# Low parts of the projected values: subtraction of the high parts on TensorE, copy on ScalarE

**Trace summary.** One profiled execution on the slowest core, in us unless ns is written; L12 is line 12 of the kernel. 1 busy time (PEld: TensorE's weight loads), 2 busy tenths in 40 slices (PEclk: granted clock), 3 DMA queues, 4 the chain that ended last, 5 costly groups with the idle time before them and its releaser, 6 DMA issues. The chain is left out here.

```text
span 2090.1 us, 59210 instructions
## 1 busy us (share of the span) xinstructions
PE 1781.6 (85%) x24267; PEld 1223.2 (59%) x24326; DVE 1735.8 (83%) x2331; ACT 1344.0 (64%) x1933; POOL 852.4 (41%) x842
## 2 busy tenths in 40 slices
PE   3799999999999999999999999999952169888885
PEld 2567667666766667676667667677731034444442
DVE  6699999999999999999989999999964956565564
ACT  5478778877877887787778778877763422222222
POOL 5024323723462263338225523731242016665665
PEclk9999999999999999999999999999975579999998
DMA  5313324553544355255425434443422545555674
GB/s 186 109 46 84 112 56 86 123 134 61 125 120 108 72 124 138 54 113 132 119 63 128 118 86 86 117 106 78 84 51 87 161 146 164 169 182 189 206 234 159
DMA packets 205999, 246.28 MB, mean 118 GB/s; under 512 B 93669, under 2 KB 134629, under 8 KB 205729
## 3 DMA queue, kind: packets, MB, share of 16 engines
q1 hardware_dynamic: 165904, 146.43, 25.9%
q0 software_dynamic: 37952, 95.47, 17.9%
q10 hardware_dynamic: 1872, 0.55, 0.1%
HBM read 137.66 MB, written 70.79 MB: 100 GB/s over the span
## 5 line engine op out<-in xcount | busy, mean ns | idle before, releaser
L877 DVE TENSOR_TENSOR a_p_low<-a_p 128x1024 f16<-128x1024 f32 (+1 forms) x896 | 1095.9, 1249 | 90.3 <-ACT a_p L707 80.6
L707 ACT ACTIVATE a_p<-ps_s 128x1024 f32<-128x1024 f32 (+1 forms) x896 | 860.4, 966 | 286.4 <-PE ps_s L504 276.3
L504 PE MATMUL ps_s<-a_q_stack,a_k_stack 96*128 96x512 f16 (+1 forms) x1664 | 513.1, 383 | 12.9 <-ACT a_p L707 11.8
L630 PE MATMUL ps_o<-a_v,a_p 128*128 128x65 f16 (+1 forms) x6656 | 447.0, 194 | 45.0 <-ACT a_o_sums L735 22.3
L630 PE MATMUL ps_o<-a_v,a_p_low 128*128 128x65 f16 (+1 forms) x6656 | 446.8, 194 | 1.5 <-issue 1.4
L630 PEld LDWEIGHTS ps_o<-a_v,a_p 128*128 128x128 bf16 (+1 forms) x6656 | 351.2, 98 | 144.9 <-DVE a_p_low L877 54.8
L541 PEld LDWEIGHTS ps_p<-wkv,a_ctx 128*128 128x128 f16 x4992 | 321.2, 98 | 140.7 <-DVE a_v L892 35.0
L541 PE MATMUL ps_p<-wkv,a_ctx 128*128 128x128 f16 x4992 | 364.8, 220 | 26.1 <-DVE a_v L892 25.2
L523 PE MATMUL ps_p<-a_ctx,wkv 128*128 128x384 f16 (+2 forms) x1536 | 350.6, 335 | 0.0
L630 PEld LDWEIGHTS ps_o<-a_v,a_p_low 128*128 128x128 f16 (+1 forms) x6656 | 317.3, 98 | 2.1 <-issue 2.1
L1957 PE MATMUL f_ph<-wi_parts,f_xt 128*128 x852 | 198.9, 384 | 44.1 <-DVE f_xt L2024 42.9
(11 more groups left out here) (242 smaller groups left out, 2041.7 us busy)
## 6 DMA issues: line engine op xcount, KB each, us to landing
a_k_stack<-a_k_parts SPq DMA_DIRECT2D x378, 80.0 KB, 2.1
d_ys<-f_y SPq DMA_DIRECT2D x71, 256.0 KB
a_ctx_raw<-in_ctx_dram POOLq DMA_DIRECT2D x64, 192.0 KB, 3.5
a_q_stack<-d_q_t SPq DMA_DIRECT2D x96, 128.0 KB, 4.1
a_xm<-in_x_dram SPq DMA_DIRECT2D x8, 1024.0 KB, 6.0
a_ctx_raw<-in_ctx_dram POOLq DMA_DIRECT2D x32, 256.0 KB, 3.5
d_q_t<-a_q_parts SPq DMA_DIRECT2D x32, 256.0 KB, 2.9
d_q_full<-a_xm SPq DMA_DIRECT2D x32, 256.0 KB, 2.8
```

What stands on the lines that cost most here:

```text
L504: mm = pe.matmul(t["ps_s"][s % 2][0:r, n * N:(n + 1) * N], t["k_stack"][v % 2][0:TERMS * DH, j, kt * P:kt * P + r], t["q_stack"][v % 2][0: ...
L630: mm = pe.matmul(t["ps_o"][:, q * VC:(q + 1) * VC], part[0:r, n * N + q * P:n * N + (q + 1) * P], val, start=(g == 0 and n == 0 and low == ...
L707: act.activation(t["p"][s % NP][0:r, 0:len(tiles) * N], t["ps_s"][s % 2][0:r, 0:len(tiles) * N], ACT.Exp, scale=float(DH) ** -0.5 / WSCALE ...
L877: dve.tensor_tensor(t["p_low"][s % NP][0:r, 0:n], full, high, ALU.subtract).then_inc(lows, 1)
```

**Old kernel.**

| what | before |
|---|---|
| median of 3 runs | 2098.51 us (2098.44 to 2099.7) |
| the profiled execution | 2091.83 us |
| its span | 2090.1 us |
| TensorE matmul busy | 1781.6 us (85%) |
| VectorE busy | 1735.8 us (83%) |
| ScalarE busy | 1344.0 us (64%) |
| GpSimd busy | 852.4 us (41%) |

**Task.**

```python
def _L0_xattn_ref(x, cond, wq, bq, wkv, bkv, wp, bp):      # B, N, C = 8, 512, 512; M = 1601; H = 16, Dh = 32
    q = _qdq(x) @ _qdq(wq).T + bq                          # int8 fake quantisation, per row
    kv = cond @ wkv.T + bkv
    k, v = jnp.split(kv, 2, axis=-1)
    ...
    attn = jax.nn.softmax(jnp.einsum('bnhd,bmhd->bhnm', q, k) * scale, axis=-1)
    o = jnp.einsum('bhnm,bmhd->bnhd', attn, v).reshape(B, N, C)
    out = _qdq(o) @ _qdq(wp).T + bp
    return out

x = x + _L0_xattn_ref(_layernorm(x, axis=-1), ctx_2048, ...)
x = x + _L0_ffn_ref(_layernorm(x, axis=-1), ...)           # 8 experts, 2 for each token, SiLU gate
```

**Modification.** From unit 1 on, the value ranges take another way to their low part. After ScalarE has copied the high part (f16) out of the bank, TensorE multiplies that high part with minus the identity and adds the product to the same bank, three slots after the range's last matmul. One slot later ScalarE copies what is left in the bank as the low part and frees the bank; VectorE has no part in it. Unit 0 and all keys keep the old way (`CUT_KINDS` holds only `"v"`). For the accumulation, only the first matmul of a value range carries the start flag. The range holds its bank for five slots after its end, where it was three. The plan moves the query quantisation and projection of later batch rows three slots ahead, and lets a side job take a bank only where the coming ranges still find one (`room_left`).

```diff
+CUT = 3
+HOLD = 6
+CUT_KINDS = ("v",)
...
+def is_cut(job):
+    return job[0] in CUT_KINDS and job[1] >= 1
...
-                    self.put(name, b, m, at + d + (36 + 12 * m if main else 21 + m))
+                    self.put(name, b, m, at + d + (33 + 12 * m if main else 21 + m))
             for kb in range(NBLK):
-                self.put("q_project", b, kb, at + (85 + 6 * kb if main else FIRST_QUERIES[kb]))
+                self.put("q_project", b, kb, at + (82 + 6 * kb if main else FIRST_QUERIES[kb]))
...
             self.put(job[0] + "_ends", job[1], job[2], s + 1)
+            if is_cut(job):
+                self.put(job[0] + "_cut", job[1], job[2], s + CUT)
+                self.put(job[0] + "_rest", job[1], job[2], s + CUT + 1)
...
+        def room_left(s):
+            after = sorted(free_from)[1:] + [s + 4]
+            for at in [at for at in starts if s < at <= s + 12]:
+                after.sort()
+                if after[0] > at:
+                    return False
+                after[0] = at + HOLD
+            return True
...
-                    start(job, self.end[job] + (3 if inside else 2))
+                    start(job, self.end[job] + (CUT + 2 if is_cut(job) else 3 if inside else 2))
...
-            while waiting and min(free_from) <= s and (not inside or alone_until <= s):
+            while waiting and min(free_from) <= s and (not inside or alone_until <= s and room_left(s)):
...
                 mm = pe.matmul(bank(job)[:, n * P:(n + 1) * P], t["ctx"][:, x_part, c, kt * P:(kt + 1) * P],
-                               t["wkv"][:, w_part, c, c0:c0 + P], start=(m == 0), stop=(m == TERMS * CC - 1))
+                               t["wkv"][:, w_part, c, c0:c0 + P], start=(n == 0 and m == 0), stop=(m == TERMS * CC - 1),
+                               skip_group_check=True)
...
+            def cut_highs(job):
+                kind, u, r = job
+                pe.wait_ge(highs, high_of(kind, u, r))
+                if job == cut_jobs[0]:
+                    pe.wait_ge(negated, 1)
...
+                    high = t["v"][u % 2][:, tiles[0]:tiles[-1] + 1, :, :].rearrange("p t h c -> p (t h) c")[:, :, 0:DH]
+                    mm = pe.matmul(bank(job)[:, 0:len(tiles) * P], t["minus"][:, :], high, start=False, stop=True,
+                                   skip_group_check=True)
+                mm.then_inc(cut, 1)
...
                 if LAG <= s < LAST + LAG:
                     do_values(s - LAG)
+                for kind in ("k", "v"):
+                    for u, r in plan.at(kind + "_cut", s):
+                        cut_highs((kind, u, r))
...
+            def rest(job):
+                kind, u, r = job
+                tiles, a, e = RANGE_TILES[r], KEY_CUTS[r], KEY_CUTS[r + 1]
+                act.wait_ge(cut, cut_jobs.index(job) + 1)
...
+                    act.copy(t["v"][u % 2][:, tiles[0]:tiles[-1] + 1, :, :].rearrange("p t h c -> p (t h) c")[:, :, DH:2 * DH],
+                             bank(job)[:, 0:len(tiles) * P].rearrange("p (t d) -> p t d", d=DH)).then_inc(freed(job), 1)
...
+            dve.tensor_scalar(t["minus"][:, :], k["id16"][:, :], -1.0, None, ALU.mult).then_inc(negated, 1)
...
                 for u, r in plan.at("v_ends", s):
-                    values_low(u, r)
+                    if not is_cut(("v", u, r)):
+                        values_low(u, r)
```

More of the change, by code:

```diff
@@ L234, in __init__ @@
             self.put(job[0] + "_ends", job[1], job[2], s + 1)
+            if is_cut(job):
+                self.put(job[0] + "_cut", job[1], job[2], s + CUT)
+                self.put(job[0] + "_rest", job[1], job[2], s + CUT + 1)
             if job[0] == "k" and job[2] >= 2:
-                self.put("stack", job[1], job[2] - 2, s + 3)
+                self.put("stack", job[1], job[2] - 2, s + (CUT + 2 if is_cut(job) else 3))
         for v in range(UNITS):
@@ L260, in start @@
             free_from[n] = until
+        starts = sorted(s for s, work in slices.items() for job, m in work if m == 0)
+        def room_left(s):
[6 more added lines that the diff above has]
+            return True
         for s in range(FIRST, END):
@@ L327, in attention_pass @@
         kv_in_v, q_first_rooted = sem("a_kv_in_v"), sem("a_q_first_rooted")
+        negated, cut = sem("a_negated"), sem("a_cut")
+        cut_jobs = [(kind[0], u, r) for s in range(FIRST, END) for kind in ("k_cut", "v_cut") for u, r in plan.at(kind, s)]
         kv_raw = t["p"]
@@ L541, in project_values @@
                 mm = pe.matmul(bank(job)[:, n * P:(n + 1) * P], t["ctx"][:, x_part, c, kt * P:(kt + 1) * P],
-                               t["wkv"][:, w_part, c, c0:c0 + P], start=(m == 0), stop=(m == TERMS * CC - 1))
+                               t["wkv"][:, w_part, c, c0:c0 + P], start=(n == 0 and m == 0), stop=(m == TERMS * CC - 1),
+                               skip_group_check=True)
                 if n == len(RANGE_TILES[r]) - 1 and m == TERMS * CC - 1:
                     mm.then_inc(projected, 1)
+            def cut_highs(job):
[4 more added lines that the diff above has]
+                tiles, a, e = RANGE_TILES[r], KEY_CUTS[r], KEY_CUTS[r + 1]
+                if kind == "k":
+                    mm = pe.matmul(bank(job)[:, 0:e - a], t["minus"][:, :], t["k_parts"][:, 0, a:e], start=False, stop=True,
+                                   skip_group_check=True)
+                else:
+                    high = t["v"][u % 2][:, tiles[0]:tiles[-1] + 1, :, :].rearrange("p t h c -> p (t h) c")[:, :, 0:DH]
+                    mm = pe.matmul(bank(job)[:, 0:len(tiles) * P], t["minus"][:, :], high, start=False, stop=True,
+                                   skip_group_check=True)
+                mm.then_inc(cut, 1)
             def turn_outputs(job):
@@ L728, in values_high @@
                          bank(("v", u, r))[:, 0:len(tiles) * P].rearrange("p (t d) -> p t d", d=DH)).then_inc(highs, 1)
+            def rest(job):
+                kind, u, r = job
+                tiles, a, e = RANGE_TILES[r], KEY_CUTS[r], KEY_CUTS[r + 1]
+                act.wait_ge(cut, cut_jobs.index(job) + 1)
+                if kind == "k":
+                    act.activation(t["k_parts"][:, 1, a:e], bank(job)[:, 0:e - a], ACT.Identity,
+                                   bias=t["bk"][:, u % NBLK:u % NBLK + 1]).then_inc(freed(job), 1)
+                else:
+                    act.copy(t["v"][u % 2][:, tiles[0]:tiles[-1] + 1, :, :].rearrange("p t h c -> p (t h) c")[:, :, DH:2 * DH],
+                             bank(job)[:, 0:len(tiles) * P].rearrange("p (t d) -> p t d", d=DH)).then_inc(freed(job), 1)
             def copy_out(head):
@@ L786, in _ @@
                     values_high(u, r)
+                for kind in ("k", "v"):
+                    for u, r in plan.at(kind + "_rest", s):
+                        rest((kind, u, r))
                 for b, n in plan.at("context", s):
@@ L982, in _ @@
                 for u, r in plan.at("k_ends", s):
-                    keys_low(u, r)
+                    if not is_cut(("k", u, r)):
+                        keys_low(u, r)
                 for u, r in plan.at("v_ends", s):
-                    values_low(u, r)
+                    if not is_cut(("v", u, r)):
+                        values_low(u, r)
                 if s > LAG + 2 and (s - LAG - 2) % SLOTS == 0 and s <= LAST + LAG + 2:
@@ L1183, in attention @@
         t["k_parts"] = sb("k_parts", [P, 2, M], F16)
+        t["minus"] = sb("minus", [P, P], F16)
         t["p"] = [sb(f"p{n}", [P, GROUP * N]) for n in range(NP)]
```

**Estimate beforehand.** Attention was taken as bound by TensorE and VectorE together, afterwards by TensorE alone; TensorE idle falling from 32 to about 20 us in 500 saves 18 us over 1,600, so 2,098.5 becomes about 2,080; predicted 2,081 us, 2,060 to 2,106.

**Effect.** Change in run time: +0.52%.

The changed kernel took 2107.19 us, the median of 18 runs (2099.97 to 2120.45), against 2097.27 us (2089.68 to 2102.55, 18 runs) for the kernel before in the same session. The ratio is 1.0052, with a 95% interval of 1.0035 to 1.0070: about 11 us slower (the medians lie 9.9 us apart). The profiled execution took 2104.96 us, with a span of 2103.2 us. Where this text gives the microseconds of a step between two kernels, they are the difference of their ratios times 2,097 us. One execution of the kernel before (6411.25 us) and one of the change without its matmuls (2693.4 us) were far slower than all others of the same kernel and are in no ratio.

A forecast was written before the change was run, and what follows sets the result against it.

The forecast's parts named there:

- two engines are full together: Attention, 400 to 900 us: TensorE busy for 467.5 of 500 us and VectorE for 466.7; neither quite the limit alone.
- each loses its 33 us to the *other: Attention: each full engine loses some 33 us in 500 to the other's delays, 12.6 us of it at a value projection.
- The price of the matmuls: TensorE in attention: 124 added matmuls, 0.16 us each for 384 columns, 0.22 for 512; 0.7 us a unit, 22 in all.
- If TensorE's idle time falls from 32 to about 20 us: Attention, per 500 us: this fall turns 500 us into 494, 18 us less over 1,600 us of attention.
- The bank wait of 12.6 us: Attention, 400 to 900 us: a value projection on TensorE waits for a bank VectorE must free; should go almost entirely.
- The waits for the low probabilities: TensorE in attention: some of these waits go too, as VectorE has room to catch up; no separate size given.
- The sum of the prediction: Whole kernel: attention 18 us shorter, experts unmoved, so 2,098.5 becomes about 2,080 us.
- ScalarE has room: Attention: ScalarE has 110 us of 500 to spare; about 21 us of added copies leave it near 82%, its score waits paying.
- VectorE would use its freed time to bring TensorE forward: Attention: VectorE sheds 24.6 us in 500, falls to 442 and can catch up, leaving TensorE alone as the limit.
- The strongest way to a slower kernel: Attention: TensorE already the limit, waits only change releaser to ScalarE, 22 us of matmuls simply added: 2,120 us; slower, chance 0.20.

**Why the prediction was wrong.**

The prediction was about 2,081 us (2,060 to 2,106), 18 us faster. The kernel took 2,107.2 us against 2,097.3, ratio 1.0052 (1.0035 to 1.0070), about 11 us slower.

**The main cause.** The change relieves VectorE and pays for it with 124 matmuls on TensorE and with the plan that it needs, and together these cost more than the relief brings. Set one behind the other by the ratios to the kernel before, each from a comparison of its own:

| step | ratio after it (95% interval) | the step |
|---|---|---|
| no low part of the values, old plan (VectorE relieved, bank freed by ScalarE's first copy) | 0.9870 (0.9840 to 0.9899) | -27 us |
| and the new plan | 0.9936 (0.9917 to 0.9955) | +14 us |
| and ScalarE's second copy | 0.9969 (0.9951 to 0.9987) | +7 us, not clear of noise |
| and the negated-identity matmuls: the change | 1.0052 (1.0035 to 1.0070) | +17 us |

The relief of 27 us is outweighed by 38 us, of which the 31 us of plan and matmuls are clear of noise. The largest price is TensorE's 124 matmuls, on the engine that is busy for 467 of 500 us: without them the changed kernel takes 0.9969 of before's time, faster than before, and with them 1.0052. The second is the plan that the change needs: with nothing else of the change it made the kernel slower, 1.0077 (1.0060 to 1.0094).

The same steps can be read in TensorE's busy and idle time from the first to the last start of a score matmul. The lines are those of the kernel before; of the low part left out in the old plan; of the low part left out in the new plan; of the change without its matmuls; and of the change:

```profile
core 0: us, PE busy (x) PEld busy (x) DVE busy (x) ACT busy (x) POOL busy (x), PEclk, DMA share, GB/s
63.65:1547.65 1484.00, 1385.31 (x21627) 1013.82 (x21683) 1376.50 (x1564) 1156.98 (x1604) 575.40 (x551) 0.99 0.41 97
...
61.67:1510.09 1448.42, 1380.19 (x21683) 1017.97 (x21683) 1301.74 (x1442) 1158.33 (x1605) 572.93 (x551) 0.99 0.42 99
...
63.26:1539.17 1475.91, 1380.58 (x21627) 1017.98 (x21683) 1322.95 (x1440) 1161.36 (x1604) 586.41 (x551) 0.98 0.41 97
...
62.62:1537.45 1474.83, 1377.93 (x21627) 1014.31 (x21683) 1321.21 (x1441) 1203.16 (x1728) 579.88 (x551) 0.99 0.41 97
...
63.57:1557.42 1493.85, 1399.46 (x21751) 1027.82 (x21807) 1329.55 (x1441) 1206.20 (x1728) 583.60 (x551) 0.99 0.41 96
```

TensorE's idle time is 98.7 us before, 68.2 us with VectorE relieved in the old plan, 95.3 us with the new plan, 96.9 us with the second copy and 94.4 us in the change; the matmuls add 21.5 us of busy time. The execution with 68.2 us was the fastest of its four, and that with 95.3 us was slower than its kernel's median, so the 27 us between them overstate the plan's price; the ratios give 14.

**That two engines are full together** was right. Each side was shown by itself: taking the 72 us of subtractions from VectorE gave 27 us, and adding 124 matmuls to TensorE alone cost 12 us (1.0059). That each loses its 33 us to the *other* was a wrong reading on VectorE's side: 24.5 us of its 33 are waits for ScalarE's exponentials.

**The price of the matmuls**, 22 us, from spacings of 0.16 and 0.22 us, was right as work: they measured 0.17 and 0.23 us, 22.9 us in all. In the time 17 us of it show.

**The step that failed: "If TensorE's idle time falls from 32 to about 20 us", in the main because "The bank wait of 12.6 us should go almost entirely, because ScalarE frees the bank at a fixed slot and the plan grants it afterwards".** That is 38 us less idle time over the 1,600 us of attention that the prediction reckoned with (the loop is 1,484 us long). It fell by 4 us, from 98.7 to 94.4 us; from 400 to 900 us it was 33.8 us instead of 32.5. The wait for *value* banks did go, 25.2 us over the attention. But the waits for key banks rose from 14.1 to 26.1 us, and 7.1 us for banks that ScalarE frees came new, so all waits for banks together fell from 39.3 to 33.2 us. The waits for the low probabilities, which were to fall too, rose from 17.1 to 21.9 us.

What stands against the step is the plan. The change holds a value range's bank for five slots instead of three, three banks serve all jobs, and the slack went out of the others. Read from the two plans, 55 key banks are handed on in the first slot that is allowed, where it was 35 (of some 124 within the attention), and in 13 of them the next job is the unit's last key range, which never happened in the plan before. Key banks are still freed by VectorE. The sum of the prediction took the plan for free; nothing in it priced the longer hold. With VectorE relieved and the old plan kept, TensorE's idle time was 68.2 us: most of the 38 us that the prediction counted on was there in that execution. With the new plan it was 95.3 us; by the ratios the plan takes back 14 of the 27 us of relief.

The timeline of the changed kernel shows such a wait (start, duration, engine; idle before it in brackets):

```profile
657.81 0.57 ACT L764 ACTIVATE a_k_parts<-ps_p,bk 128x384 f16<-128x384 f32 x1
...
657.97 0.75 DVE L1144 SCALAR_TENSOR_TENSOR a_xn_parts<-a_o_full,a_rstd,a_xn_parts 128x512 f16<-128x512 f32 x1
...
658.64 2.35 DVE L937 TENSOR_TENSOR a_p_low<-a_p 128x1024 f16<-128x1024 f32 x2
...
660.91 0.61 DVE L943 SCALAR_TENSOR_TENSOR a_k_parts<-ps_p,bk,a_k_parts 128x384 f16<-128x384 f32 x1
...
661.59 0.58 PE L548 MATMUL ps_p<-a_ctx,wkv 128*128 128x321 f16 x3 [1.37 <-DVE a_k_parts L943]
```

ScalarE has the key's high part out at 658.4 us. VectorE, behind with a layer-norm part (L1144) and two low-probability subtractions, comes to the key's low part only at 660.91, and the plan has put the unit's last key range on this very bank, three slots after the range before it. So TensorE stands still for 1.37 us. This group (L548) waited 12 times, 12.7 us in all, and not once in the kernel before. The other key-bank waits, 13.4 us at the value projection (L566), stand where the kernel before had 13.5 us at the query projection. With VectorE's relief and the old plan those fell to 4.6 us; the new plan kept them. The Trainium skill, "Perfetto Trace Analysis", section "Matmuls", wants independent matmul groups to rotate through different PSUM banks so that the evacuation of one overlaps the matmuls of the next. There is such a rotation in both kernels, and these rows agree on why it is wanted: with its slack used up, TensorE waits for the evacuation.

**That ScalarE has room** was right (403 of 500 us busy, 82% expected and 81% measured). Its extra copies cost 7 us by the ratios and 2 us by the medians, which is not clear of noise. VectorE did wait longer for exponentials, but not because of them. From 60 to 1570 us its waits are these, in the kernel before; with the low part left out in the new plan, so without the second copy; and in the change:

```profile
DVE a_p_low L877 <- ACT a_p L707: 80.6, 134, 4.8
...
DVE a_p_low L934 <- ACT a_p L751: 112.4, 177, 4.8
...
DVE a_p_low L937 <- ACT a_p L752: 124.5, 200, 3.1
```

Most of the rise comes with VectorE's relief and no second copy; with that copy and no matmuls they are 115.7 us. What rises with the second copy is TensorE's wait for the attention sums to be emptied, from 12.4 to 28.7 us (22.3 us in the kernel before), while its waits for the low probabilities fall from 28.5 to 20.9 us.

**That VectorE would use its freed time to bring TensorE forward** held only in part. Its idle time in 500 us rose from 33 to 51 us. TensorE's waits for the low probabilities rose from 4.6 to 7.2 us. ScalarE's longer list isn't the reason. Over the attention these waits were 17.1 us before, 30.4 us with only the queries' rounding and projection three slots earlier, 30.9 us with the new plan alone and 28.5 us with the new plan and no low part, all without a second copy, and 19.2 us with no low part in the old plan. So they rise with the queries' earlier place. They don't carry the loss, as the kernel with only the queries earlier was 6 us faster than before.

**The strongest way to a slower kernel** named the right mechanism, TensorE's waits that only change their releaser, with the matmuls added on top; its 2,120 us left out that VectorE's relief is worth 27 us. It had a chance of 0.20 and should have had more. The trace before already said that TensorE's idle was 32 us in 500, so 22 us of new work, 7 us in 500, could be paid only by taking away more than a fifth of all its waits, and a gain of 18 us only by taking away more than a third.

**What to carry to other kernels.**

Work moved to the engine that is already busy for 93% of a stretch is paid in large part, here 12 to 17 us of 23: ask first whether the idle time that is left there can vanish at all, and by which wait. A change that makes a buffer live longer has a second price, and it isn't on the buffer that was changed: look at who takes the *other* buffers at their earliest slot, and at the engine that frees them. It is worth running the new schedule alone, with the old work in it: here that one run showed 16 us of loss before anything of the idea itself was on the chip.

**What the runs showed of the hardware.**

A wait of 4 us on TensorE can cost more than 4 us. In the kernel with the new plan alone and VectorE's subtractions in place, a value projection waits 4.11 us for a key's bank, until 405.3 us. The busy times and the granted clock (the column after POOL) around it:

```profile
core 0: us, PE busy (x) PEld busy (x) DVE busy (x) ACT busy (x) POOL busy (x), PEclk, DMA share, GB/s
401.00:405.30 4.30, 0.19 (x3) 0.02 (x2) 3.28 (x11) 0.75 (x1) 2.21 (x6) 0.89 0.58 150
405.30:414.90 9.60, 9.55 (x113) 7.55 (x115) 7.61 (x9) 5.17 (x9) 8.25 (x14) 0.69 0.25 77
414.90:421.70 6.80, 6.80 (x115) 5.01 (x113) 6.80 (x7) 5.77 (x8) 6.06 (x7) 1.00 0.74 194
```

After the standstill TensorE is granted 0.69 of the full clock for 9.6 us, so part of them at 1.2 GHz and the rest at 2.4 GHz, and then 1.00 again. In that kernel's timeline the same pair of score matmuls takes 1.04 us at 406.58, where it took 0.60 us at 396.63:

```profile
396.63 0.60 PE L529 MATMUL ps_s<-a_q_stack,a_k_stack 96*128 96x512 f16 x2
...
405.28 0.61 PE L566 MATMUL ps_p<-wkv,a_ctx 128*128 128x128 f16 x4 [4.11 <-DVE a_k_parts L937]
...
406.58 1.04 PE L529 MATMUL ps_s<-a_q_stack,a_k_stack 96*128 96x512 f16 x2
```

Worked out from those rows, 9.6 us at 0.69 instead of 1.00 are 3.0 us lost behind a wait of 4.1 us. Over 400 to 900 us that kernel was granted 0.96, and before and the changed kernel 0.99. This is part of how the plan alone could cost 16 us while TensorE's idle time in the attention loop grew by only 7 us, from 98.7 to 105.5 (its busy time over the span grew from 1781.6 to 1793.0 us, with the same 24,267 matmuls). The changed kernel waits for 2.2 us at the same place in six batch rows, and these waits were followed by 0.83, 1.00 and 0.82 over the 9.6 us behind those at 406.6, 595.3 and 784.2 us. In the kernel before a wait of 3.38 us, until 1073.5 us, was followed by 1.00. So the length of a single wait doesn't settle what follows it. The Trainium skill, "TensorE: Matmul & The Clock Gate", section "Part 1: The HAM clock gate (the "warmup" mystery)", says that the array's clock is gated to 1.2 GHz after idleness and comes back with activity; the rows of the 4.1 us wait agree, and show it in the middle of a kernel that is otherwise busy throughout.
